# Routed experts: the pair of blocks 126 and 127 taken first in place of last

**Trace summary.** The page is one execution under the profiler, slowest core; times in us unless marked ns, Lnnn a source line. Parts: engine busy times, 40 slices in busy tenths (PEclk is TensorE's granted clock), DMA queues, the critical chain, the costliest instruction groups (busy, mean ns, idle before and its releaser), DMA issues.

```text
span 1639.7 us, 41525 instructions
## 1 busy us (share of the span) xinstructions
PE 1506.1 (92%) x14714; PEld 1099.9 (67%) x14716; DVE 1045.2 (64%) x1828; ACT 828.9 (51%) x1252; POOL 895.8 (55%) x1121
## 2 busy tenths in 40 slices
PE   3689999999999999987699999999999999999995
PEld 2345555555555555543577888889888888888884
DVE  7567888888888888877468887743333333333332
ACT  1266666666666666655223335534444444444442
POOL 2144555555555555544131777747666666666663
PEclk9699999999999999999699999999999999999998
DMA  2333333333333333344867954446666666666662
GB/s 84 97 92 91 116 99 115 106 104 117 94 109 112 110 105 111 97 118 103 169 164 213 221 114 99 92 111 104 105 99 101 101 99 105 98 103 97 103 101 37
DMA packets 283156, 181.03 MB, mean 110 GB/s; under 512 B 160625, under 2 KB 273649, under 8 KB 282962
## 3 DMA queue, kind: packets, MB, share of 16 engines
q1 hardware_dynamic: 244370, 130.25, 31.4%
q0 software_dynamic: 30016, 35.55, 14.9%
q10 hardware_dynamic: 8576, 12.58, 2.4%
HBM read 83.91 MB, written 60.17 MB: 88 GB/s over the span
## 4 chain that ended last, share of the span: by engine, by line
PE 62%; DVE 9%; DMA 9%; SPq 6%; issue 5%; POOL 4%; ACT 4%; ACTq 0%; POOLq 0%; DVEq 0%
PE bank L1582 19%; PE pair_s L1856 12%; PE bank L1717 6%; PE bank L1856 6%; PE pair_t L1856 6%; SPq L442 4%; PE pair_s L1644 4%; DMA qk_d<-qkl 3%; PE bank L1752 3%; PE pair_t L1691 3%; ACT prob L883 2%; DMA k_op<-qk_d 2%; POOL prob L685 1%; DVE early L1503 1%; POOL tok_d L767 1%
## 5 line engine op out<-in xcount | busy, mean ns | idle before, releaser
L883 ACT ACTIVATE prob<-pair_t 128x1024 f32<-128x1024 f32 x320 | 327.8, 1024 | 228.6 <-PE pair_t L1691 223.8
L685 POOL TENSOR_SCALAR_AFFINE_SELECT prob<-prob 128x256 f32<-128x256 f32 (+1 forms) x448 | 198.5, 457 | 330.5 <-ACT prob L883 322.6
L808 POOL DMA_INDIRECT out_x<-ysb,tok_rows x135 | 217.1, 1608 | 156.5 <-ACT ysb L1019 107.6
L992 ACT CAST early<-early 128x512 f16<-128x512 f32 (+1 forms) x206 | 124.3, 603 | 324.1 <-DVE early L1503 302.0
L1509 DVE TENSOR_TENSOR early<-early 128x512 f16<-128x512 f32 (+1 forms) x206 | 138.9, 674 | 137.9 <-ACT early L992 135.2
L1503 DVE SCALAR_TENSOR_TENSOR early<-pair_s,h_s,sg 128x512 f32<-128x512 f32 (+1 forms) x103 | 75.2, 730 | 226.5 <-PE pair_s L1856 215.8
L1582 PE MATMUL bank<-wbuf,early 128*128 x1620 | 188.7, 273 | 4.7 <-DVE early L1509 3.4
L1856 PE MATMUL pair_s<-xt,wbuf 128*128 128x256 f16 x1704 | 188.7, 267 | 2.3 <-ACT sg L984 1.4
L767 POOL DMA_INDIRECT tok_d<-tok_w,dest_i x128 | 135.4, 1058 | 99.2 <-DVE dest_i L1426 58.2
L1717 PE MATMUL bank<-prob,v_op 128*32 128x512 f32 (+3 forms) x2048 | 178.8, 444 | 5.1 <-POOL prob L685 5.0
L1158 DVE TENSOR_REDUCE mx<-pair_s 128x2 f32<-128x1024 f32 x128 | 156.8, 1225 | 41.0 <-PE pair_s L1664 40.2
(11 more groups left out here) (272 smaller groups left out, 2735.9 us busy)
## 6 DMA issues: line engine op xcount, KB each, us to landing
q_op<-qk_d SPq DMA_DIRECT2D x192, 64.0 KB, 2.6
k_op<-qk_d SPq DMA_DIRECT2D x192, 64.0 KB, 2.7
x_in<-in_L_attn_x SPq DMA_DIRECT2D x16, 512.0 KB, 3.9
qk_d<-qkh SPq DMA_DIRECT2D x32, 256.0 KB, 2.2
qk_d<-qkl SPq DMA_DIRECT2D x32, 256.0 KB, 2.6
xres<-in_L_attn_x SPq DMA_DIRECT2D x16, 512.0 KB, 4.6
x_d<-x SPq DMA_DIRECT2D x32, 256.0 KB, 2.2
xhl_d<-xhl SPq DMA_DIRECT2D x32, 256.0 KB, 2.5
```

What stands on the lines that cost most here:

```text
L685: last = nc.gpsimd.affine_select(out=v, in_=v, compare_op=ALU.is_ge, fill=0.0, base=0, pattern=[[0, v.shape[1]], [1, P]], channel_multipli ...
L808: pool.indirect_dma_start(out=out, out_offset=bass.IndirectOffsetOnAxis(ap=tok_rows[:, block, 0:1], axis=0), in_=ysb[:, here], in_offset=N ...
L883: nc.scalar.activation(prob[:, half, u].rearrange("p a n -> p (a n)"), pair_t[:].rearrange("p a n -> p (a n)"), ACT.Exp, scale=exp_by).the ...
```

**Old kernel.**

| what | us |
| --- | --- |
| time before, median of 3 runs | 1647.81 (1647.56 to 1649.53) |
| the profiled execution | 1641.4 |
| span of its profile | 1639.7 |
| TensorE busy in the span | 1506.1 (92%) |
| TensorE busy from 1400 to 1600 us | 198.37 of 200 |
| TensorE busy from 1622 to the end, 1640 us | 0.71 of 18 |

**Task.**

```python
def _swiglu(x, wg, wu, wd):
    return jax.nn.silu(x @ wg) * (x @ wu) @ wd
xf = x.reshape(-1, H)
...
probs = jax.nn.softmax(logits, axis=-1)
tk_probs, tk_idx = jax.lax.top_k(probs, TOP_K)
tk_probs = tk_probs / (jnp.sum(tk_probs, axis=-1, keepdims=True) + EPS)
...
out = _swiglu(xf, sWg, sWu, sWd)
for e in range(NUM_EXPERTS):
    out = out + w[:, e:e + 1] * _swiglu(xf, Wg[e], Wu[e], Wd[e])
return out.reshape(B, S, H)
```

**Patch.** The loop that fills `ORDER` starts with pair 63 and then takes pairs 0 to 62; the singles stay after every eighth pair taken. The place of a block in `ysb` and its turn there (`y_place`) are shifted by two blocks, so that block 126 has turn 0, and so are the counts behind `blk_wait`, for which `blk_turn` gets four more columns. TensorE loads its first weight offset for the pair that is now first. The work on each block is the same.

```diff
-        blk_turn = sb("blk_turn", [1, 2 * DBL], F32)
+        blk_turn = sb("blk_turn", [1, 2 * DBL + ROWS_AHEAD], F32)
...
-        for d in range(DBL):
+        for n in range(DBL):
+            d = (n - 1) % DBL
             ORDER.append((d, 2 * d, 2))
-            if d % APART == APART - 1 and d < DBL - 1:
-                ORDER.append((DBL + d // APART, 2 * DBL + d // APART, 1))
+            if n % APART == APART - 1 and n < DBL - 1:
+                ORDER.append((DBL + n // APART, 2 * DBL + n // APART, 1))
...
         def y_place(block):
 
-            return (block % ROWS_AHEAD, block // ROWS_AHEAD) if block < 2 * DBL else (ROWS_AHEAD, block - 2 * DBL)
+            if block >= 2 * DBL:
+                return ROWS_AHEAD, block - 2 * DBL
+            turn = (block + 2) % (2 * DBL)
+            return turn % ROWS_AHEAD, turn // ROWS_AHEAD
...
-            nc.gpsimd.iota(blk_turn[:], [[16, 2 * DBL // ROWS_AHEAD], [0, ROWS_AHEAD]], base=0, channel_multiplier=0,
+            nc.gpsimd.iota(blk_turn[:], [[16, 2 * DBL // ROWS_AHEAD + 1], [0, ROWS_AHEAD]], base=0, channel_multiplier=0,
...
                     here, turn = y_place(BLOCK_AT[k - 1])
                     before = 16 * turn + 16
-                    if ROWS_AHEAD < block < 2 * DBL and BLOCK_AT[k - 1] == block - 1:
+                    if turn > 0 and block < 2 * DBL and BLOCK_AT[k - 1] == block - 1:
                         before = pool.value_load(blk_wait[0:1, block - 1:block], min_val=16, max_val=16 * BLOCKS)
                     pool.wait_ge(y_added[here], before)
...
                 V.scalar_tensor_tensor(out=blk_wait[:, 0:2 * DBL - 1], in0=flags[:, 1:], scalar=16.0,
-                                       in1=blk_turn[:, 0:2 * DBL - 1], op0=ALU.mult, op1=ALU.add
+                                       in1=blk_turn[:, 2:2 * DBL + 1], op0=ALU.mult, op1=ALU.add
                                        ).then_inc(S["blk_done"], 1)
...
-            pe.reg_load(offset[0], unit_off[0:1, 0:1])
+            pe.reg_load(offset[0], unit_off[0:1, ORDER[0][0]:ORDER[0][0] + 1])
```

**Estimate beforehand.** TensorE was taken to set the pace through the routed experts, leaving only the tail behind its last matmul to give much: 1647.8 - 4.6 = 1643.2 us, with nothing of this size added at the front; range 1641.3 to 1646.8 us.

**Outcome.** Run time stayed within half a per cent, down by 0.48%.

| what | before | after |
| --- | --- | --- |
| median, us | 1647.56 (7 runs, 1643.0 to 1649.84) | 1637.1 (7 runs, 1634.14 to 1642.22) |
| ratio after / before | | 0.9952 (95% interval 0.9934 to 0.9969) |
| span of the profile, us | 1639.7 | 1634.5 |
| TensorE busy, us | 1506.1 | 1507.8 |
| first routed matmul, us | 1083.23 | 1083.24 |

The kernel became faster. The two medians differ by 10.5 us; the ratio of the table is not the plain quotient of the medians (0.9937), and by it the gain is 7.9 us of 1647.6. The two profiled executions differ by only 5.2 us.

What follows compares the result with a forecast made beforehand.

Steps and rivals of the forecast that it cites:

- blocks 126 and 127 wait each for the add ahead, blocks 124 and 125 do not: In the tail: pair 63's adds go out 4.72 and 4.63 us apart, full pair 62's 1.86 us apart.
- The size of the tail's gain: Behind the last matmul: last add issued at 1625.7 in place of 1630.34 us, so the kernel ends 4.6 us earlier.
- the front costs nothing: At the front: adds run serially in either order, GpSimd idles 4.4 us per pair, so nothing of 4.6 us is added.
- the strongest way to end slower: Routed experts: adds opening an expert delay gathers, seven places at 0.9 us lose 6.3 us, about 1649.5; chance of slower 0.04.
- the base of the sum: Whole kernel: the time before, taken as 1647.8 us, from which the tail's gain of 4.6 us was subtracted.

**Why the prediction was right on the mechanism, wrong on two sizes.**

**The main cause.** The kernel is faster because its tail behind the last matmul is about 3.7 us shorter (3.6 to 3.9 between the traces of the two kernels): the last two adds into `out` no longer wait each for the landing of the one ahead. From the first of the last four adds to the end it took 20.57 us before and 16.83 after. Two edits show it. With the pair that may hold odd blocks moved to the middle, where it relieves the tail and leaves the front as it was, the tail was 16.8 us and the kernel took 0.9975 of the time before (0.9955 to 0.9995). With that pair first, but the last two adds made serial by constant waits, the tail was 20.6 us again and the time 0.9997 (0.9977 to 1.0017) of that before.

**The step "blocks 126 and 127 wait each for the add ahead, blocks 124 and 125 do not" held.** The last two adds went out 4.63 us apart before and 1.86 us apart after. An indirect add of 128 rows (128 KB) took 3.6 to 3.9 us to land in the tails of the eight traces, and another 0.9 us went until the add that waited for it was issued. The Trainium skill, "DMA: Bandwidth & Descriptors", in the section "Anatomy of one DMA — SWDGE (gpsimd) path", says that most of a DMA's fixed cost is the receipt of the write at its target, which comes before the semaphore can move. The trace agrees in so far as GpSimd is busy only 1.55 us with an issue, while the semaphore tells of the landing 3.6 to 3.9 us after the start; how the rest divides into transfer and receipt no run here shows. The fit in the same section, 2.0 us + bytes / 436e3, would give 2.3 us for 128 KB as an estimate; the traces have 3.6 to 3.9, and they decide.

**The size of the tail's gain was forecast as 4.6 us and is 3.74: this term was mis-sized.** GpSimd waits twice ahead of an add, first for the add two blocks back, then, with a count that it loads from `blk_wait` in between, for the add just ahead. The forecast took 0.88 us from the landing of the add waited for to the next issue, read from a place where the wait that ended last was the one behind the load. In the new tail the last wait to end is the one ahead of it, the load (0.57 us) runs only then, and landing to issue is 1.8 us. The forecast had the add of block 124 at 1623.85 us; this execution is 1.46 us ahead of the one before at the start of the tail, so that would be 1622.39, and the add went out at 1623.30, 0.91 us later. With the load placed ahead of both waits the gap between the second and the third of the last four adds was 2.96 us, where it was 3.5 to 3.8 us in the four other traces with the short tail, and the tail 16.0 us where it was 16.6 to 16.8. That shows most of the missing time.

**The step "the front costs nothing" held, within what can be measured.** The order alone, with the last two adds serial, measured 0.9997. TensorE's pace from the first routed result to that of the last but one unit is the same in both traces (start 1095.27 to 1616.35 us before, 1093.82 to 1614.88 after, 521.1 us each), so the strongest way to end slower, adds that open an expert delaying a gather, cost nothing.

**The step that put the time outside the range is the base of the sum, with the range around it.** The forecast subtracted the gain from 1647.8 us, the median of 3 runs, and gave a range of 5.5 us, 1641.3 to 1646.8; 1637.1 us were measured. The gain was forecast too large by 0.9 us, which puts the forecast too low, so it did not cause that. The base was too high by 3.0 us: 77 runs of the kernel before have a mean of 1644.8, and less the tail's 3.7 us that is 1641.1, already below the range. And the range left no room for the scatter: the kernel before took 1635.57 to 1651.74 us in 35 runs on one chip. The three comparisons of the same changed kernel gave 0.9952, 0.9981 and 0.9969, and the kernel before against itself 1.0003. The first interval (0.9934 to 0.9969) leaves out the tail's 3.74 us of 1647.6 (0.9977); the second (0.9963 to 1.0) and the third (0.9951 to 0.9987) hold it. Taken together, 31 runs of the changed kernel have a mean of 1639.7 us and 77 of the kernel before 1644.8: 5.1 us, with a standard error of 0.8 (chips not kept apart). Without the first comparison it is 24 runs against 70 and 4.2 us, with a standard error of 0.8. So the 7.9 us of the first comparison are the tail's 3.7 and about 4 that did not come back at that size; what made its runs differ more is not shown. That the 5.1 us lie near the forecast gain of 4.6 is no merit of the forecast, as the tail gave 3.7.

**Where the scatter lies.** Ahead of the change: the scatters of the routing began at 893.55 and 895.88 us in the two traces of the kernel before, at 894.53, 890.63 and 894.92 in the three of the changed kernel, and at 891.69 to 900.12 in those of the three edits. A smaller part is at the hand-over to the routed experts, where the chain of waits runs through GpSimd's scatters, the load of `tok_rows` (the numbers of the rows to gather) and the first gathers. How long the scatters and this load take together goes with what TensorE then waits in excess of the 0.7 us that every trace has:

| trace | first pair | first scatter to `tok_rows` landed, us | TensorE's wait, us |
| --- | --- | --- | --- |
| kernel before | 0 | 181.4 | 2.3 |
| kernel before, second | 0 | 181.0 | 2.5 |
| changed, load of the count ahead | 63 | 181.0 | 4.2 |
| changed, pair 63 in the middle | 0 | 178.6 | 0.2 |
| changed, last two adds serial | 63 | 178.5 | 0 |
| changed kernel, three traces | 63 | 178.3 to 178.4 | 0 |

The order of the units is first used by the gathers behind this load, so what makes the difference of 2.4 to 3.1 us lies ahead of them, and either first pair comes with either value. These traces give no ground to put the gain at the hand-over, seen in the first two of them, down to the first pair.

**What stays open.** Both traces of the kernel before have the longer stretch of scatters and load, and all three of the changed kernel the shorter; whether that is chance, eight traces cannot tell. Whether some 1 us beyond the tail belongs to the change is open too, as 5.1 less 3.7 is within two standard errors. Why the stages ahead of the routing vary by some 10 us is not known.

**What to carry to other kernels.**

Put the work whose order is forced (here adds that may hit the same rows) anywhere but last: ahead of the end it hides behind the matmuls, at the end every landing of 3.6 to 3.9 us is paid in full. When the gap behind a wait is taken from a trace, look which of several waits ended last there; a load that stands between two waits cost nothing where the second wait ended last, and was paid where the first did. And before a gain of 0.3% is set against a median of three runs, count the scatter of the runs; a stretch measured from one event to another in the trace (20.57 against 16.83 us) shows such a gain where whole times hardly do. Take the base of a forecast from enough runs to see their spread as well.

**What was unexpected of the hardware.**

From the first routed result to that of the last but one unit, all eight traces take 521.0 to 521.2 us, and the tails of one kind repeat to 0.2 us, while the stages ahead of the routing move by up to 9.5 us between executions (first scatter 890.63 to 900.12 us) at mean granted clocks of 0.971 to 0.979. The same DMA, the load of `tok_rows`, landed after 3.8 us in the first trace before, 3.4 with the load of the count ahead, and 2.1 to 2.2 in the other six. And one wait of 3.12 us of TensorE, in the execution with the load of the count ahead, was followed by a granted clock of 0.50 for some 6 us, which cost another 2.8 us; after the waits of up to 1.7 us at the same place in the two traces of the kernel before the matmuls kept their pace (2.79 us for the same group).
